# Pivot and diagonal of the Householder steps read from their broadcast rows, six modulation sections computed as rows, and the constants of the steps ahead of the others

## What was changed

The two products of one column go. The square root reads the first element of R[1], with a scale of 4 in place of the doubled operand, and the pivot comes from the copied row Ms. The constants twice and -0.25 become the identity and -1. The six sections of the modulations are computed as rows of eight in steps 18 to 22 and 24, the bias as a 97th contraction row; four of them are transposed in step 26. The replicated loads of their third chunks (24 DMAs) go. On GpSimd the constants of the steps and the signal for them come first, the others behind; the memset of vf moves to VectorE. A tile named spare keeps the placement of later tiles.

```diff
-MODS_AT = tuple(range(19, 31))
-GATES_AT = (56, 58, 60, 62)
+MODS_AT = 26
+GATES_AT = (18, 19, 20, 21, 22, 24)
+GATE_OF = (2, 5, 3, 4, 0, 1)
+MOD_ROW = (4, 5, 2, 3)
...
 # SyncE
-            sp.dma_start(wad[:], ...)
-            sp.dma_start(bad[:], ...)
-            for k, s in enumerate((0, 1, 3, 4)):
-                for r in range(3):
-                    sp.dma_start(wad2[:, :, k, 32 * r:32 * r + 32], ...)
-                    sp.dma_start(bad2[:, k, 32 * r:32 * r + 32], ...)
+            sp.dma_start(wad[0:CH], ...)
+            sp.dma_start(wad[CH:CH + 1, 0, :], b_adaln...)
...
 # GpSimd
+            link(pool.memset(below[:], -1.0))
...
+            link(pool.memset(sT[CH:CH + 1], 1.0))
+            pool.memset(sc[:], 0.0).then_inc(S["const"], 1)
+            pool.wait_ge(S["s_silu"], 2)
+            pool.tensor_tensor(sT[0:CH], cT[:], eT[:], ALU.mult).then_inc(S["s_silu"], 1)
+            pool.wait_ge(S["s_silu"], 3)
             link(pool.tensor_copy(identb[:], ident[:]))
...
-            link(pool.memset(vf[:], 0.0))
...
-            pool.memset(sc[:], 0.0).then_inc(S["const"], 1)
+            pool.memset(sc[:, 5:6], 0.0).then_inc(S["const"], 1)
...
 # ScalarE
-                act.wait_ge(S["qrG"], j + 1)
-                act.activation(sc[:, 4:5], bank[7][:, 0:1], ACT.Sqrt).then_inc(S["sigma"], 1)
                 act.wait_ge(S["qrD"], j + 1)
                 act.activation(Ms[:], R[0][:, j:j + D + 1], ACT.Copy).then_inc(S["m_sb"], 1)
+                act.wait_ge(S["qrE"], j + 1)
+                act.activation(sc[:, 4:5], R[1][:, j:j + 1], ACT.Sqrt, scale=4.0).then_inc(S["sigma"], 1)
                 side(j)
...
 # VectorE
-            v.wait_ge(S["const"], 1)
+            v.memset(vf[:], 0.0).then_inc(S["at_sb"], 1)
...
-            x0 = bank[6][:, 0:1]
+            x0 = Ms[:, 0:1]
...
-                v.wait_ge(S["qrX"], j + 1)
+                v.wait_ge(S["m_sb"], j + 1)
                 link(v.tensor_scalar(sgn, x0, 0.0, 0.5, ALU.is_ge, ALU.subtract))
                 v.wait_ge(S["sigma"], j + 1)
                 link(v.tensor_tensor(nb, sig, sgn, ALU.mult))
                 signal(v.scalar_tensor_tensor(w, x0, nb, nb, ALU.add, ALU.mult))
-                v.wait_ge(S["m_sb"], j + 1)
-                v.wait_ge(S["qrE"], j + 1)
...
 # TensorE
-                if k in MODS_AT:
-                    ...
-                        for t in range(NCH):
-                            mm(dst, w, sT[:, t, :], start=(t == 0), stop=False)
-                        last = mm(dst, w, ones[0:1, 0:NB], start=False, stop=True)
+                if k == MODS_AT:
+                    pe.wait_ge(S["gates"], 12)
+                    for s, g in enumerate(MOD_ROW):
+                        for c in range(2):
+                            pe.transpose(bank[5][:, ...], gts[:, g, c * 128:c * 128 + 128], ident[0:NB, 0:NB])
+                        last = pe.transpose(bank[5][0:STACK, ...], gts[:, g, 256:256 + STACK], ident[0:NB, 0:NB])
...
-                        mm(bank[4 + g % 2][0:NB, 0:C], sT[:, t, :], wad[:, t, cols], start=(t == 0), stop=False)
-                    mm(bank[4 + g % 2][0:NB, 0:C], ones[0:1, 0:NB], bad[:, cols], start=False, stop=True)
+                        rows = CH + (t == 0)
+                        last = mm(bank[6 + g % 2][0:NB, 0:C], sT[0:rows, t, :], wad[0:rows, t, cols], ...)
...
-                mm(bank[7][:, 0:1], bc(ident[D:128, D + j:D + j + 1], [D, 128]), X[D:128, j:j + 1], ...)
-                mm(bank[6][0:D, 0:1], bc(halved[:, j:j + 1], [D, D]), X[0:D, j:j + 1], ...)
-                mm(R[0][0:D, j:j + D + 1], bc(twice[:, j:j + 1], [D, D]), X[0:D, j:j + D + 1], ...)
+                mm(R[0][0:D, j:j + D + 1], bc(ident[0:D, j:j + 1], [D, D]), X[0:D, j:j + D + 1], ...)
                 mm(R[1][:, j:j + D + 1], bc(ident[D:128, D + j:D + j + 1], [D, 128]), X[D:128, j:j + D + 1], ...)
```

More of the change, by code:

```diff
@@ L80 @@
 VROW = D // NVF
-MODS_AT = tuple(range(19, 31))
-GATES_AT = (56, 58, 60, 62)
-GATE_OF = (2, 5, 3, 4)
+MODS_AT = 26
+GATES_AT = (18, 19, 20, 21, 22, 24)
+GATE_OF = (2, 5, 3, 4, 0, 1)
+MOD_ROW = (4, 5, 2, 3)
 SQ0 = 32
@@ L157, in build @@
         mneg = sb("mneg", [128, D], F32, a)
-        twice = sb("twice", [D, D], F32, a)
         halved = sb("halved", [D, D], F32, a)
@@ L173, in build @@
         UT = sb("UT", [D, C], F32, a)
-        sT = sb("sT", [CH, NCH, NB], F32, a)
+        sT = sb("sT", [CH + 1, NCH, NB], F32, a)
         cT = sb("cT", [CH, NCH, NB], F32, a)
         eT = sb("eT", [CH, NCH, NB], F32, a)
[L177 to L180, removed]
+        wad = sb("wad", [CH + 1, NCH, 6 * C], F32, a)
         modt = sb("modt", [128, NB, 12], F32, a)
-        gts = sb("gts", [NB, 4, C], F32, a)
+        gts = sb("gts", [NB, 6, C + 64], F32, a)
         wts = sb("wts", [CH, 4, NCH, 512], F32, a)
@@ L200, in build @@
         fsb = sb("fsb", [D, NB, NSQ + 1], F32, a)
+        spare = sb("spare", [D, 2368], F32, a)
         Gs = sb("Gs", [D, NB, C], F32, a)
@@ L288, in build @@
  p_sq sq_ready rotm p_rot rot_ready rot_out
- qrG qrX qrE qrD sigma m_sb upd at_ps at_sb p_U U_ready UT_ready
+ qrE qrD sigma m_sb upd at_ps at_sb p_U U_ready UT_ready
  wq_split dch pch
@@ L457, in _ @@
                 load_wt(n)
-            sp.dma_start(wad[:], w_adaln.rearrange("(t p) n -> p t n", p=CH)).then_inc(S["ld_wad"], 16)
-            sp.dma_start(bad[:], b_adaln.rearrange("(o n) -> o n", o=1)).then_inc(S["ld_wad"], 16)
-            for k, s in enumerate((0, 1, 3, 4)):
-                for r in range(3):
[L462 to L465, removed]
+            sp.dma_start(wad[0:CH], w_adaln.rearrange("(t p) n -> p t n", p=CH)).then_inc(S["ld_wad"], 16)
+            sp.dma_start(wad[CH:CH + 1, 0, :], b_adaln.rearrange("(o n) -> o n", o=1)).then_inc(S["ld_wad"], 16)
             late = [(n, n % NE, LATE[n // NE]) for n in range(len(LATE) * NE)]
@@ L490, in _ @@
             store_unit(*late[-1])
-            sp.wait_ge(S["mods"], 8)
+            sp.wait_ge(S["mods"], 2)
             sp.dma_start(mod_d.rearrange("b p k -> p b k"), modt[:]).then_inc(S["vec_out"], 16)
-            sp.wait_ge(S["gates"], 4)
-            sp.dma_start(gate_d, gts[:]).then_inc(S["vec_out"], 16)
+            sp.wait_ge(S["gates"], 12)
+            sp.dma_start(gate_d, gts[:, 0:4, 0:C]).then_inc(S["vec_out"], 16)
             sp.wait_ge(S["vec_out"], 32)
@@ L704, in _ @@
                                     pattern=[[-1, 128]], channel_multiplier=1))
+            link(pool.memset(below[:], -1.0))
+            link(pool.affine_select(out=below[:], in_=below[:], compare_op=ALU.is_gt, fill=0.0, base=0,
+                                    pattern=[[-1, 2 * D]], channel_multiplier=1))
+            link(pool.tensor_copy(mneg[0:D], below[0:D, 0:D]))
+            link(pool.tensor_copy(mneg[D:128], below[D:128, D:128]))
+            link(pool.memset(X[0:D, D:2 * D], 0.0))
+            link(pool.tensor_copy(X[D:128, D:2 * D], ident[D:128, D:128]))
+            link(pool.memset(sT[CH:CH + 1], 1.0))
[3 more added lines that the diff above has]
+            pool.wait_ge(S["s_silu"], 3)
             link(pool.tensor_copy(identb[:], ident[:]))
@@ L711, in _ @@
             link(pool.memset(modt[:], 0.0))
[L712 to L717, removed]
             link(pool.tensor_scalar(halved[:], ident[0:D, 0:D], 0.5, None, ALU.mult))
             link(pool.tensor_scalar(i15[:], ident[0:D, 0:D], 1.5, None, ALU.mult))
-            link(pool.memset(X[0:D, D:2 * D], 0.0))
-            link(pool.tensor_copy(X[D:128, D:2 * D], ident[D:128, D:128]))
-            link(pool.memset(vf[:], 0.0))
             link(pool.memset(ltri[:], 1.0))
@@ L743, in _ @@
             pool.wait_ge(S["pch"], chain[0])
-            pool.memset(sc[:], 0.0).then_inc(S["const"], 1)
-            pool.wait_ge(S["s_silu"], 2)
-            pool.tensor_tensor(sT[:], cT[:], eT[:], ALU.mult).then_inc(S["s_silu"], 1)
+            pool.memset(sc[:, 5:6], 0.0).then_inc(S["const"], 1)
+            pool.wait_ge(S["const"], 2)
             def split_unit(n, e):
@@ L936, in side @@
                                        .rearrange("p (r c) -> p r c", r=VROW), ACT.Copy).then_inc(S["vf_ready"], 1)
-                if k == MODS_AT[-1]:
+                if k == MODS_AT:
                     act.wait_ge(S["p_mods"], 1)
[L940 to L945, removed]
+                    for c, rows in ((slice(0, 2), 128), (slice(2, 3), STACK)):
+                        src = bank[5][0:rows, 0:96].rearrange("p (s c b) -> p s c b", s=4, c=3)[:, :, c]
+                        dst = modt[0:rows].rearrange("p b (s c) -> p s c b", s=4)[:, :, c]
+                        act.activation(dst, src, ACT.Copy).then_inc(S["mods"], 1)
                 if k in GATES_AT:
@@ L948, in side @@
                     act.wait_ge(S["p_gates"], g + 1)
-                    act.activation(gts[:, g, :], bank[4 + g % 2][0:NB, 0:C], ACT.Copy, bias=float(g == 3)).then_inc(S["gates"], 1)
+                    src = bank[6 + g % 2][0:NB]
```

(43 more changed lines are left out.)

## What the kernel has to compute

```python
U, _ = jnp.linalg.qr(P)                          # P is 288 x 64
v = jax.nn.silu(cond) @ W.T + b                  # 8 x 2016, the upper triangle of A
R = expm(A)                                      # A antisymmetric, 8 x 64 x 64
z = einsum('btn,nd->btd', x, U)
x = x + einsum('btd,nd->btn', z @ R - z, U)
mod = jax.nn.silu(c) @ w_adaln + b_adaln         # 8 x 1728
sh_msa, sc_msa, g_msa, sh_mlp, sc_mlp, g_mlp = jnp.split(mod, 6, axis=-1)
h = ln(x) * (1 + sc_msa) + sh_msa                # then attention: x = x + g_msa * o
xn = ln(x) * (1 + sc_mlp) + sh_mlp               # then top-2 of 4 experts: x + g_mlp * moe
```

## Baseline

| what | value |
|---|---|
| median of 3 runs | 1779.55 us (1778.65 to 1786.17) |
| profiled execution, its time / its span | 1784.51 / 1782.6 us |
| mean granted clock of TensorE | 0.937 of full |
| granted clock, 17 to 285 us / 285 to 325 us | 1.00 / 0.83 |
| busy, PE / DVE / ACT / POOL | 1587.1 / 968.0 / 760.8 / 532.4 us |
| 142 to 240 us: PE / DVE / ACT busy in 98 us | 96.19 / 54.85 / 11.90 us |
| column 0 placed in X (L1259) / last update of X (L1280) | 16.80 / 282.67 us |
| a step with small work beside it, start to start | 72.69 to 75.59: 2.90 us |
| first product of steps 18, 25 and 32 | 82.61, 106.20, 148.19 us |

### One profiled run, no edit

One profiled execution on the slowest core, in us unless ns is written; L12 is line 12 of the kernel. 1 busy time (PEld: TensorE's weight loads), 2 busy tenths in 40 slices (PEclk: granted clock), 3 DMA queues, 4 the chain that ended last, 5 costly groups with the idle time before them and its releaser, 6 DMA issues. The chain is left out here.

```text
span 1782.6 us, 26750 instructions
## 1 busy us (share of the span) xinstructions
PE 1587.1 (89%) x8655; PEld 1070.9 (60%) x8655; DVE 968.0 (54%) x2450; ACT 760.8 (43%) x1433; POOL 532.4 (30%) x615
## 2 busy tenths in 40 slices
PE   6888998689998999999899998844999999999996
PEld 2577875333444444354444434434989899999986
DVE  2456543487687777777778776241333433343332
ACT  1111112247665555555555565402444444444442
POOL 2141002241314352625435251732131313131211
PEclk9999999679999989899999989656999999999998
DMA  4641000334333543647354361629687777778675
GB/s 96 135 128 40 1 1 15 113 104 135 108 125 105 184 163 99 230 115 245 105 193 156 96 210 49 236 93 352 233 283 235 270 247 256 258 244 260 240 240 172
DMA packets 159802, 292.73 MB, mean 164 GB/s; under 512 B 31709, under 2 KB 136637, under 8 KB 152390
## 3 DMA queue, kind: packets, MB, share of 16 engines
q1 hardware_dynamic: 139374, 238.59, 40.7%
q0 software_dynamic: 20320, 52.80, 9.9%
HBM read 196.06 MB, written 94.88 MB: 163 GB/s over the span
## 5 line engine op out<-in xcount | busy, mean ns | idle before, releaser
L1366 DVE TENSOR_REDUCE mx<-ringR 128x1 f32<-128x512 f32 x512 | 343.0, 682 | 90.7 <-PE ringR L1970 88.9
L1049 ACT ACTIVATE PT<-ringS 128x512 f32<-128x512 f32 x512 | 295.5, 595 | 188.9 <-PE ringS L1982 158.7
L1702 DVE TENSOR_TENSOR Gl<-GF,Gh 128x512 fp32r<-128x512 f32 (+1 forms) x171 | 110.6, 650 | 280.8 <-ACT Gh L1174 280.6
L1970 PE MATMUL ringR<-Ks,Qs 108*128 108x512 bf16 x512 | 211.4, 414 | 46.1 <-DVE mx L1366 32.1
L911 POOL DMA_INDIRECT out_y<-et,xg x70 | 118.3, 1690 | 443.1 <-DVE et L1720 415.4
L1918 PE MATMUL ringS<-xn,wt 128*128 128x512 f32 (+1 forms) x1026 | 248.0, 377 | 1.4 <-DVE xn L1693 1.4
L1169 ACT ACTIVATE GF<-ringS,b1s 128x512 f32<-128x512 f32 (+1 forms) x171 | 111.9, 654 | 292.8 <-PE ringS L1920 291.1
L1982 PE MATMUL ringS<-Qs,Ks 111*128 111x512 bf16 x512 | 204.6, 406 | 2.3 <-ACT PT L1049 2.3
L1918 PEld LDWEIGHTS ringS<-xn,wt 128*128 128x128 f32 x1026 | 179.5, 190 | 30.2 <-DVE xn L1693 1.8
L1970 PEld LDWEIGHTS ringR<-Ks,Qs 108*128 108x128 bf16 x512 | 55.4, 109 | 184.4 <-DVE mx L1366 107.6
L1996 PE MATMUL bankO<-PT,Va 128*32 128x512 f32 x1024 | 158.2, 665 | 1.6 <-issue 0.8
(11 more groups left out here) (402 smaller groups left out, 2839.7 us busy)
## 6 DMA issues: line engine op xcount, KB each, us to landing
wt<-split_scratch SPq DMA_DIRECT2D x57, 1824.0 KB, 11.7
split_scratch<-rec SPq DMA_DIRECT2D x36, 608.0 KB, 3.3
Qs<-qk_scratch SPq DMA_DIRECT2D x192, 72.0 KB
qk_scratch<-prt SPq DMA_DIRECT2D x96, 126.0 KB
xr<-slot_scratch SPq DMA_DIRECT2D x16, 704.0 KB, 5.5
xg<-slot_scratch SPq DMA_DIRECT2D x16, 592.0 KB, 3.9
Ks<-qk_scratch SPq DMA_DIRECT2D x32, 216.0 KB
raw<-in_w SPq DMA_DIRECT2D x36, 144.0 KB, 3.5
```

Source lines behind the costliest of these rows:

```text
L1049: act.activation(PT[:, h % 2, kt, :], shifted_bank(4 * h + kt), ACT.Exp, scale=SCALE)\
L1366: v.tensor_reduce(mx[:, q, s, t:t + 1], R[t % 2][:], AX.X, ALU.max, negate=True).then_inc(S["smax"], 1)
L1970: mm(r, Qs[0:KROWS, h, t * 128:(t + 1) * 128], Ks[0:KROWS, h, :], start=True, stop=True)\
```

## Expected

The first 285 us of one core were taken to bound it: 64 serial orthogonalisation steps, everything behind waiting for the last. Gains of 11 + 7 + 1 + 14 + 16 = 49 us gave 1731 us, range 1720 to 1743.

## Measured

Change in run time: -3.2%.

| what | before | after |
|---|---|---|
| median | 1781.1 us (4 runs, 1778.65 to 1786.17) | 1723.15 us (4 runs, 1721.92 to 1727.58) |
| ratio after to before, 95% interval | | 0.9683 (0.9661 to 0.9704) |
| profiled execution, its time / its span | 1784.51 / 1782.6 us | 1727.58 / 1725.6 us |
| start of the last update of X | 282.67 us | 226.78 us |

The kernel is 58 us faster. The two traces share this out as follows; a step is counted from one update of X on VectorE to the next. (In the table ahead of the prediction 82.61 is the first product of step 19 and 148.19 that of step 31; steps are numbered from 0.)

What follows compares the result with a forecast made beforehand.

Steps and rivals of the forecast that it cites:

- five terms: Gains along the 64 steps: earlier start 11, steps 0 to 17 7, modulations 1, squaring pairs 14, late sections 16 us.
- The steps start 11 us earlier: Kernel start: constants signal near 3.6 us, first column held until about 5, steps start near 6 us instead of 17.
- A plain step takes 2.73 instead of 2.90 us, steps 0 to 17 give 7: Early steps: TensorE some 0.7 us shorter, the chain gains less; steps 0 to 17, a mixture, give 7 us.
- A pair of squaring steps gives 0.9 us, 14 in sum: Squaring steps of 3.64 us: full ones gain 0.7, every second waits for predicated copies; sixteen pairs give 14 us.
- The four late gate rows give 16 us: Four late sections make a step 7.67 instead of 3.64 us; without them 16 us go.
- Early rows cost 5 us, and the column products give back about as much, 1 us net: Six sections in steps 18 to 24 cost some 5 us; column-wise modulations leaving steps 19 to 30 return about that.
- Attention and experts keep their time, unless the clock falls: Behind the steps: instructions unchanged; strongest way to no gain, a clock fall in the attention costing 50 us, leaves 1780 us.
- the granted clock as full through the steps: TensorE's granted clock: taken as full through the 64 steps and 0.83 just after.

Runs made afterwards that it cites:

- the start alone: Kernel before with only the step constants and their signal first on GpSimd, other constants behind a second signal, vf memset on VectorE: 1769.1 us, ratio 0.9936.

## Afterwards

### Why the prediction was right

The prediction was 1731 us, 1720 to 1743; measured were 1723.15 us. The path through the 64 steps was the right place: of the 57.0 us by which the two profiled spans differ, 55.9 are gained by the start of the last update. The forecast's sum for this path was 49 us, in five terms. Two of them came out low, one 0.8 us high, so the result does not rest on errors that cancel.

**The main cause** is the pair of one-column products that each step loses on TensorE, with root and pivot read from the broadcast rows instead. The kernel before with this part alone took 1746.08 instead of 1779.68 us: 33.6 of the 58 us. The modulations as early rows alone gave 18.6 us (1761.06), the constants of the steps ahead of the others alone 10.6 us (1769.1). The three sum to 62.8, since the parts overlap: a late gate row costs 4.0 us where TensorE is full, but 3.4 where the step has room (its step takes 6.48 instead of 3.1 us), and the column products of steps 25 to 31 cost less there too.

- *The steps start 11 us earlier.* Right: the first product starts 11.05 us earlier. The first update gains only 10.2, since the copy of the row now comes before the root, and ScalarE's table load for the root (1.28 us) falls between them; the forecast did not have it. With the start alone the last update is 11.3 us early.
- *A plain step takes 2.73 instead of 2.90 us, steps 0 to 17 give 7.* Right: 2.71 instead of 2.91, and 7.0 us by step 18. GpSimd's splitting of weights takes a part of these steps in both kernels: it falls on steps 17 and 18 before and on steps 15 to 17 after, and steps 15 to 18 together went from 12.84 to 12.65 us only, where four plain steps would have gained 0.8.
- *A pair of squaring steps gives 0.9 us, 14 in sum.* Mechanism right, size too small: a pair fell from 7.28 to 6.11 us, and steps 32 to 63 give 18.7 us beside the gate rows. The forecast gave 0.7 us to the full step and left 0.2 for the one that waits for the copies; measured are 0.90 (3.64 to 2.74) and 0.27 (3.64 to 3.37). In the full step the products ahead of the squares take 0.97 instead of 1.75 us, and the sixteen squares 1.77 instead of 1.89, which was not in the sum. The squares take 1.89 us where a product with 128 weight columns follows them (in the kernel before, and with the modulations alone changed), and 1.74 to 1.77 where one with 64 follows (in the kernel after, with the two products alone gone, and with them put back behind the others). With the two products put back behind the others, 8.5 us of these steps' gain were lost, all in the steps without copies.
- *The four late gate rows give 16 us.* Right: 31.05 us in four steps instead of four times 3.64, less 0.35 that the step behind the first gives back, 16.1 us; with the modulations alone changed it was 16.1 too.
- *Early rows cost 5 us, and the column products give back about as much, 1 us net.* Right for the modulations: with them alone changed, steps 19 to 24 grew by 4.6 us and steps 25 to 31 gave 4.9 back, 0.4 net. The kernel after gains 3.9 us there (steps 19 to 24 23.28 to 24.20, steps 25 to 31 45.24 to 40.44), because these steps lose the two products too: alone that gave 5.2 us in steps 19 to 31. The forecast counted the loss of the two products in steps 0 to 17 and 32 to 63 only; its sum has nothing for it in the steps between.
- *Attention and experts keep their time, unless the clock falls.* Nearly. Up to the first score product the profiled execution lost 4.7 us to TensorE's slower level of the clock, which a second execution of the same kernel did not. What follows gained 5.8 us (2.8 in the attention, 3.0 in the experts); no run shows why. The forecast also read the granted clock as full through the steps. The products show that this reading is wrong, as told below; it entered no term.

### What to carry to other kernels

In a serial loop with other work tucked behind each step, list the steps by what ends them. Here two products removed were worth 0.90 us where TensorE was full, 0.20 where only the chain of the step got shorter, and 0.27 where another engine's copies now hold the step. Look there for one-element products and copies whose value already stands in a row that is broadcast anyway. Move independent work from the full steps to those with room, and signal what the first step needs before any other constant is built.

### What the runs showed of the hardware

**TensorE runs the steps at the slower of its two levels, though the profile lists the granted clock as 1.00 there.** In step 62 of the kernel before the weight loads of the parts of a gate row, 288 columns each, start 0.48 us apart (274.62, 275.10, 275.58). Two parts of the same width span 0.70 us in the rotations of its second profile, and 1.22 us in those of the first profile of the kernel after, at the slower level:

```profile
274.62 0.13 PEld L1777 LDWEIGHTS ringS<-wad,sT 96*8 96x8 f32 x1 [0.34 <-issue]
...
275.10 0.13 PEld L1777 LDWEIGHTS ringS<-wad,sT 96*8 96x8 f32 x1 [0.35 <-issue]
...
298.17 0.70 PE L1888 MATMUL ringR<-UT,RT 64*64 64x288 f32 x2
```

(The first two lines are of the first profile of the kernel before, the third of its second.) The six parts of a row in steps 19 to 24 of the kernel after take the same 3.05 us as those of the late rows before. Windows over the first profile of the kernel after give 1.00 for 226 to 276 us, although its products of 512 columns at 264.7 to 270 us still start 0.43 us apart, and 0.23 only from 270.4. So the column is not to be trusted ahead of the first change that it shows, and the 1.00 up to 285 us, the 0.83 behind it and the mean of 0.937 in the table ahead of the prediction are too high. Behind the first change it holds: windows of the kernel before (the fence has busy time of PE, PEld, DVE, ACT, POOL, then granted clock, DMA share, GB/s)

```profile
316.00:321.00 5.00, 4.55 (x11) 3.56 (x12) 0.00 (x0) 1.08 (x2) 0.40 (x1) 0.50 0.32 105
321.00:327.00 6.00, 6.00 (x26) 4.03 (x24) 4.07 (x6) 2.72 (x5) 2.33 (x2) 0.99 0.11 30
```

and products of 512 columns around 321 us in its second profile:

```profile
320.01 0.63 PE L1918 MATMUL ringR<-Hh,wql 128*126 128x512 f32 x1
320.44 0.63 PE L1918 MATMUL ringR<-Hl,wqh 128*126 128x512 f32 x1
...
321.27 0.40 PE L1918 MATMUL ringR<-Hh,wql 128*126 128x512 f32 x1
321.50 0.39 PE L1918 MATMUL ringR<-Hl,wqh 128*126 128x512 f32 x1
```

They start 0.43 us apart, 1.2 columns a ns, which is the level of 1.2 GHz, and then 0.23 us apart, the level of 2.4 GHz. Before this rise TensorE had run without pause since 316.43 us. It had been idle from 305.3 to 309.9 us and for the 3.4 us up to 316.43.

**Where the clock rises differs between executions of one kernel.** The first profile of the kernel after went through all six products for z and the rotations at the slower level and rose at 270.4 us; the second rose in the last product for z, which ends at 241.7. That is 5.0 us to the first score product between two executions. Of the eight profiles three, of three kernels, went through the rotations at the slower level. The Trainium skill ("TensorE: Matmul & The Clock Gate", Part 1: The HAM clock gate) says that the slow state is the default and that activity lifts it, and that the chip's watch on it is not restarted with the kernel, so that the moment varies, by about half a microsecond from run to run. The traces agree with the default and with a variation, but not with its size: here it is some 29 us in one kernel. That the watch runs on is not shown by a run here.

**VectorE slows down while GpSimd works.** In the kernel after (timeline), during the splitting of weights:

```profile
52.44 0.28 DVE L1276 SCALAR_TENSOR_TENSOR X<-rowt,sc,X 128x64 f32<-128x64 f32 x1
...
57.33 0.79 POOL L763 TENSOR_TENSOR rec<-raw,rec 128x288 fp32r<-128x288 f32 x1
...
59.11 0.84 DVE L1276 SCALAR_TENSOR_TENSOR X<-rowt,sc,X 128x64 f32<-128x64 f32 x1
```

The same update of X takes three times as long. The slow update moves with the splitting: in the kernel before GpSimd splits from 75.86 to 82.2 us, the update at 78.25 takes 0.90 us, and those at 72.35 and 75.25 take 0.28 and 0.29. No run took the splitting away.
